# First attention of a fused block: four heads' weighted sums as four column tiles of TensorE, and shifted scores by key tile

## Chip, cores and metric

One core of one Trainium2 chip runs the whole program in one launch. The metric is device microseconds from start to end of an execution. Engines: TensorE (PE, with its weight loads PEld), VectorE (DVE), ScalarE (ACT), GpSimd (POOL) and SyncE (SP), which issues the loads.

## What is computed

Four steps over x of 8 x 512 x 256, each with a residual: a first attention (8 heads, latent queries, keys and values of width 32), a mixture of 32 experts, a second, causal attention (16 heads), and the mixture again. The change is inside the first attention:

```
c_q, c_kv = h W_DQ + b_DQ, h W_DKV + b_DKV          # width 32 each
q = [c_q W_UQ + b_UQ, c_q W_QR + b_QR]              # per head, 128 + 32
k = [c_kv W_UK + b_UK, h W_KR + b_KR]
attn = softmax(q k^T / sqrt(160)) ; o = attn v      # v from c_kv
x = x + o W_O + b_O
```

The kernel multiplies the weights of queries and keys together ahead of time, so that the scores of a head are one product over 98 rows, and the weighted sum is taken over the 32 latent values; W_UV and W_O are applied together in the next stage.

## The kernel before

The program is a row of stages with a barrier between each two: setup, `prepare_a` (latents of all 8 batches, kept in SBUF), `heads_a` (the stage that changes), `mix`, `experts`, `heads_b`, `mix`, `experts`, `collect`. Inside a stage each engine has its own program written out by hand, and semaphores hold them together. `pipeline` unrolls a ring of slots; `item(d)` in a slot is the head that began d slots ago, so a slot works on several heads at different steps.

`heads_a` goes over 64 heads (8 batches x 8). For one head:

- `key_stack` (TensorE, line 600): p_k = gt . kk, an fp32 product of 512 columns; `key_high` (ScalarE, 653) and `key_parts` (VectorE, 714) split it into high and low parts, kst.
- `scores` (607): for each of four query tiles, fp32r, 98 rows; `maximum` (VectorE, 719) takes the negative row maximum; `maximum_parts` (723, 725) splits it in two.
- `maximum_rows` (614): a 128-column product that turns the maxima into rows; ScalarE copies them into rows 96 to 99 of cm (674, four small copies).
- `shifted` (621): for each of four key tiles, kst^T . cm over 100 rows, which is the scores transposed and already less the maximum; ScalarE takes the exponential (660) into pt.
- `weighted` (629): for each key tile vt^T . pt, fp32, with 64 output columns: 32 values and 32 ones, so that the sums of the exponentials come along.
- `copied` (666, 668): ScalarE copies sums and values, 32 partitions each, into quarters of two tiles; once in four heads VectorE takes the reciprocal (703) and the product (708) into `ut`.

The banks p_s and p_t are double, p_k and p_m single. One slot of TensorE is key_stack, maximum_rows, and four times scores, weighted, shifted. SyncE loads kk, gt, cm and vt again for every head. GpSimd stores 32 pieces of zeros into the experts' input, one for every eight exponentials.

Of the kernel before, what the change touches and what calls it, by code (L numbers as in the profile page):

```python
# [18 lines left out]
F32 = mybir.dt.float32  # L19
# [7 lines left out]
P = 128  # L27
# [483 lines left out]
def heads_a(nc, C, T, L):  # L511

    R, RB = HA, 4  # L520
    FOUR = P // DC
    with ExitStack() as stack:
        sp = Space(nc, stack, "ha")
        cm = [sp.sb(f"cm{i}", [P, S], F32R) for i in range(RB)]
        kk = [sp.sb(f"kk{i}", [KKW, S]) for i in range(RB)]
        gt = [sp.sb(f"gt{i}", [KKW, P]) for i in range(RB)]
        vt = [sp.sb(f"vt{i}", [P, QT, 2 * DC]) for i in range(RB)]
        khi = [sp.sb(f"khi{i}", [P, S], F32R) for i in range(2)]
        kst = [sp.sb(f"kst{i}", [P, S], F32R) for i in range(RB)]
        nmax = [sp.sb(f"nmax{i}", [P, QT]) for i in range(RB)]  # L530
        mrow = [sp.sb(f"mrow{i}", [P, QT, P // QT], F32R) for i in range(RB)]
        pt = [sp.sb(f"pt{i}", [P, QT, S]) for i in range(2)]
        sums = [sp.sb(f"sums{i}", [P, S]) for i in range(2)]
        o = [sp.sb(f"o{i}", [P, S]) for i in range(2)]
        rec = sp.sb("rec", [P, S])
# [4 lines left out]
        p_o = [sp.ps(f"p_o{i}", [P, S]) for i in range(2)]  # L540
        p_k, p_m = (sp.ps(x, [P, S]) for x in ("p_k", "p_m"))
        keys_loaded = [sp.sem(f"keys_loaded{i}") for i in range(RB)]
        queries_loaded = [sp.sem(f"queries_loaded{i}") for i in range(RB)]
        k_psum = [sp.sem(f"k_psum{i}") for i in range(RB)]
        values_loaded = [sp.sem(f"values_loaded{i}") for i in range(RB)]
        last_shifted = [sp.sem(f"last_shifted{i}") for i in range(RB)]
        o_psum = [sp.sem(f"o_psum{i}") for i in range(RB)]
        (khi_ready, kst_ready, s_psum, max_done, mhi_done, mrow_ready, m_psum, cm_ready, t_psum, exp_done,
         sums_ready, o_copied, rec_done, u_done, one_ready) = (
            sp.sem(x) for x in ("khi_ready", "kst_ready", "s_psum", "max_done", "mhi_done", "mrow_ready",  # L550
                                "m_psum", "cm_ready", "t_psum", "exp_done", "sums_ready", "o_copied", "rec_done",
                                "u_done", "one_ready"))
# [14 lines left out]
        def buffer(x):  # L567
            return x.p % RB

        def before(x):  # L570

            return x.turn * (R // RB) + x.p // RB

        def four(x):
            return x.turn * (R // FOUR) + x.p // FOUR

        @block.sync
        def _(eng):
            with eng.Fori(0, B) as b:
                for h in range(HA):  # L580
                    i, used = h % RB, b * (R // RB) + h // RB

                    eng.wait_ge(k_psum[i], used)
                    eng.dma_start(kk[i][:], L.kk[:, b, :]).then_inc(keys_loaded[i], 16)
                    eng.dma_start(gt[i][:], C.gt[:, h, :]).then_inc(keys_loaded[i], 16)
                    wait_apart(eng, C, last_shifted[i], used)
                    eng.dma_start(cm[i][0:KS, :].bitcast(F32), L.cm[:, b, :].bitcast(F32)).then_inc(queries_loaded[i], 16)
                    eng.wait_ge(o_psum[i], used)
                    eng.dma_start(vt[i][:], L.vt[:, b, :, :]).then_inc(values_loaded[i], 16)
            for i in range(RB):  # L590
                eng.wait_ge(keys_loaded[i], 32 * NA // RB)
                eng.wait_ge(queries_loaded[i], 16 * NA // RB)
                eng.wait_ge(values_loaded[i], 16 * NA // RB)

        @block.tensor
        def _(eng):
            def key_stack(x):
                eng.wait_ge(keys_loaded[buffer(x)], (before(x) + 1) * 32)
# [3 lines left out]
            def scores(x, t):  # L602
                if t == 0:
                    eng.wait_ge(queries_loaded[buffer(x)], (before(x) + 1) * 16)
                    eng.wait_ge(kst_ready, x.n + 1)
                wait(eng, max_done, x.n * QT + (t - 1))
                eng.matmul(p_s[t % 2][:], cm[buffer(x)][0:KS, t * P:(t + 1) * P], kst[buffer(x)][0:KS, :],  # L607
                           start=True, stop=True).then_inc(s_psum, 1)

            def maximum_rows(x):  # L610

                eng.wait_ge(mrow_ready, x.n + 1)
                wait(eng, cm_ready, x.n * QT)
                eng.matmul(p_m[:, 0:P], mrow[buffer(x)][:].rearrange("p t r -> p (t r)"), C.identr[:],
                           start=True, stop=True).then_inc(m_psum, 1)

            def shifted(x, t):
                if t == 0:
                    eng.wait_ge(cm_ready, (x.n + 1) * QT)
                wait(eng, exp_done, x.n * QT + (t - 1))  # L620
                ins = eng.matmul(p_t[t % 2][:], kst[buffer(x)][0:KST, t * P:(t + 1) * P], cm[buffer(x)][0:KST, :], start=True, stop=True)  # L621
                ins.then_inc(last_shifted[buffer(x)] if t == QT - 1 else t_psum, 1)

            def weighted(x, t):
                if t == 0:
                    eng.wait_ge(values_loaded[buffer(x)], (before(x) + 1) * 16)
                    wait(eng, o_copied, x.n - 1)
                eng.wait_ge(exp_done, x.n * QT + (t + 1))
                ins = eng.matmul(p_o[x.p % 2][0:2 * DC, :], vt[buffer(x)][:, t, :], pt[x.p % 2][:, t, :], start=(t == 0), stop=(t == QT - 1))  # L629
                if t == QT - 1:  # L630
                    ins.then_inc(o_psum[buffer(x)], 1)

            def slot(u, item):
                if item(0):
                    key_stack(item(0))
                if item(2):
                    maximum_rows(item(2))
                for t in range(QT):
                    if item(1):
                        scores(item(1), t)  # L640
                    if item(3):
                        weighted(item(3), t)
                    if item(2):
                        shifted(item(2), t)

            pipeline(eng, NA, R, 5, slot)

        @block.scalar
        def _(eng):
            def key_high(x):  # L650
                eng.wait_ge(k_psum[buffer(x)], before(x) + 1)
# [3 lines left out]
            def exponentials(x, t):  # L655
                if t < QT - 1:
                    eng.wait_ge(t_psum, x.n * (QT - 1) + (t + 1))
                else:
                    eng.wait_ge(last_shifted[buffer(x)], before(x) + 1)
                eng.activation(pt[x.p % 2][:, t, :], p_t[t % 2][:], ACT.Exp, scale=SCALE_A).then_inc(exp_done, 1)  # L660

            def copied(x):
                i, place = x.p // FOUR % 2, slice(x.p % FOUR * DC, (x.p % FOUR + 1) * DC)
                eng.wait_ge(o_psum[buffer(x)], before(x) + 1)
                wait(eng, rec_done, four(x) - 1)
                eng.activation(sums[i][place, :], p_o[x.p % 2][DC:2 * DC, :], ACT.Copy).then_inc(sums_ready, 1)
                wait(eng, u_done, four(x) - 1)
                eng.activation(o[i][place, :], p_o[x.p % 2][0:DC, :], ACT.Copy).then_inc(o_copied, 1)

            def slot(u, item):  # L670
                if x := item(2):
                    eng.wait_ge(m_psum, x.n + 1)
                    for t in range(QT):
                        eng.activation(cm[buffer(x)][ROW_KB:KST, t * P:(t + 1) * P], p_m[t * DC:t * DC + KST - ROW_KB, 0:P],  # L674
                                       ACT.Copy).then_inc(cm_ready, 1)
                    exponentials(x, 0)
                if item(0):
                    key_high(item(0))
                if x := item(2):
                    exponentials(x, 1)  # L680
                if item(4):
                    copied(item(4))
                if x := item(2):
                    exponentials(x, 2)
                    exponentials(x, 3)

            pipeline(eng, NA, R, 5, slot)

        @block.vector
        def _(eng):  # L690
            eng.memset(one[:], 1.0).then_inc(one_ready, 1)
            eng.wait_ge(one_ready, 1)
            for i in range(RB):
                eng.memset(mrow[i][:].bitcast(F32), 0.0).then_inc(one_ready, 1)
            eng.wait_ge(one_ready, RB + 1)
            for i in range(RB):
# [1105 lines left out]
```

## Time and profile before

| | us |
|---|---|
| median of 3 runs | 3103.09 (3096.63 to 3104.45) |
| the profiled execution | 3101.32 |
| its span in the trace | 3099.7 |
| TensorE busy, mean granted clock | 2534.5 (82%), 0.907 |
| VectorE, ScalarE, GpSimd busy | 1680.0, 1309.6, 1276.8 |
| first key stack of `heads_a` to the end of its last product | 122.4 to 631.3 |

The busy shares are means over stages with different limits. The chain that ended last covers only the end of the span (POOL 3%), so the stage is read from views limited to it: busy time by stretch, the timeline, and instructions grouped by line. Matmuls are pipelined and their ends are modelled, so the distance from one start to the next is what an instruction costs.

### The profile page before, as it was taken

Reading aid. Unit: us, or ns where it says so; the run is one execution under the profiler, and the core shown is the slowest. Engines: PE = TensorE matmul, PEld = TensorE weight load, DVE = VectorE, ACT = ScalarE, POOL = GpSimd, SP = SyncE. Lnnn points to the kernel's source line nnn. Section 1 sums busy time; section 2 is a strip of 40 time slices with the busy share of each in tenths; the row PEclk is TensorE's granted clock in tenths of the full one; section 3 lists DMA queues with packets and bytes.
Section 4 is the critical chain, followed back from the end, with each engine's and each line's share of the span. In section 5 each row is a group of like instructions: output and inputs, shape, how many; then the busy total and the mean of one; then the engine's idle time right before and its main releaser. Section 6 shows DMA issues by size and latency. Waiting matters only on the chain. (4 is left out here: it accounts for less than half of the span.)

```text
span 3099.7 us, 49300 instructions
## 1 busy us (share of the span) xinstructions
PE 2534.5 (82%) x14956; PEld 1818.4 (59%) x14956; DVE 1680.0 (54%) x3676; ACT 1309.6 (42%) x3116; POOL 1276.8 (41%) x1450
## 2 busy tenths in 40 slices
PE   4799999967749999539999999999698859999400
PEld 2333333335449999526666666666576659999400
DVE  4556665658834444236666666665276734444223
ACT  1366666621115545315555555566211125455200
POOL 0100000016655556344545454533144555565576
PEclk8899999988879999769999999999899979999755
DMA  2133333212145555311111111100334145555243
GB/s 88 54 107 107 107 108 107 93 55 92 79 141 170 185 174 177 114 46 35 49 36 49 38 46 37 47 22 22 109 107 139 71 133 188 170 182 185 78 126 108
DMA packets 194292, 308.74 MB, mean 100 GB/s; under 512 B 20804, under 2 KB 133447, under 8 KB 194152
## 3 DMA queue, kind: packets, MB, share of 16 engines
q1 hardware_dynamic: 152648, 177.13, 17.7%
q0 software_dynamic: 41504, 129.86, 12.5%
q8 instruction: 74, 1.21, 0.2%
q14 instruction: 66, 0.54, 0.1%
HBM read 153.60 MB, written 117.44 MB: 87 GB/s over the span
## 5 line engine op out<-in xcount | busy, mean ns | idle before, releaser
L1451 POOL TENSOR_SCALAR hb_pr<-hb_pr,hb_rec 128x128 f32<-128x128 f32 (+3 forms) x512 | 262.7, 531 | 380.2 <-DVE hb_rec L1678 379.3
L1607 ACT ACTIVATE hb_pr<-hb_p_s,hb_nmax 128x128 f32<-128x128 f32 (+3 forms) x512 | 265.1, 526 | 244.9 <-DVE hb_nmax L1674 244.9
L629 PE MATMUL ha_p_o<-ha_pt,ha_vt 128*64 128x512 f32 x512 | 275.6, 621 | 0.0
L719 DVE TENSOR_REDUCE ha_nmax<-ha_p_s 128x1 f32<-128x512 f32 x256 | 174.3, 687 | 178.8 <-PE ha_p_s L607 177.3
L564 POOL DMA_DIRECT2D expert_in<-ha_zeros x32 | 28.1, 877 | 462.7 <-ACT ha_pt L660 447.4
L660 ACT ACTIVATE ha_pt<-ha_p_t 128x512 f32<-128x512 f32 x256 | 152.4, 595 | 139.6 <-PE ha_p_t L621 138.3
L1674 DVE TENSOR_REDUCE hb_nmax<-hb_p_s 128x2 f32<-128x256 f32 (+3 forms) x256 | 203.2, 818 | 7.6 <-PE hb_p_s L1526 3.5
L1539 PE MATMUL hb_p_t<-k_ident,hb_pr 128*128 128x128 f32 x1280 | 180.8, 281 | 26.0 <-POOL hb_pr L1451 17.8
L1539 PEld LDWEIGHTS hb_p_t<-k_ident,hb_pr 128*128 128x128 f32 x1280 | 142.8, 142 | 67.8 <-issue 29.5
L621 PEld LDWEIGHTS ha_p_t<-ha_cm,ha_kst 100*128 100x128 f32 x256 | 48.2, 188 | 210.3 <-ACT ha_pt L660 151.9
L907 POOL DMA_INDIRECT expert_in<-mb_h,mb_index x128 | 127.2, 994 | 80.3 <-DVE mb_index L832 41.3
L907 POOL DMA_INDIRECT expert_in<-ma_h,ma_index x128 | 126.0, 984 | 80.0 <-DVE ma_index L832 41.8
L1460 POOL DMA_INDIRECT hb_rows<-expert_out,hb_index x128 | 131.5, 1027 | 64.6 <-issue 45.9
L1551 PE MATMUL hb_p_o<-hb_pt,hb_v 128*64 128x512 f32 (+3 forms) x1024 | 155.7, 447 | 0.8 <-ACT hb_pt L1625 0.8
L1299 POOL DMA_INDIRECT c_rows<-expert_out,c_index x128 | 130.4, 1019 | 46.7 <-issue 40.7
L1223 DVE TENSOR_TENSOR eb_hid<-eb_act,eb_p 128x320 f32<-128x320 f32 x128 | 62.2, 486 | 130.5 <-ACT eb_act L1173 130.4
L1223 DVE TENSOR_TENSOR ea_hid<-ea_act,ea_p 128x320 f32<-128x320 f32 x128 | 62.1, 485 | 130.2 <-ACT ea_act L1173 130.1
L621 PE MATMUL ha_p_t<-ha_cm,ha_kst 100*128 100x512 f32 x256 | 128.8, 503 | 2.1 <-ACT ha_cm L674 1.9
L1258 POOL TENSOR_TENSOR ea_w_lo<-ea_w,ea_w_hi 128x512 fp32r<-128x512 f32 (+1 forms) x64 | 123.0, 1922 | 11.7 <-POOL ea_w_hi L1256 11.7
L1258 POOL TENSOR_TENSOR eb_w_lo<-eb_w,eb_w_hi 128x512 fp32r<-128x512 f32 (+1 forms) x64 | 122.6, 1916 | 11.7 <-POOL eb_w_hi L1256 11.7
L979 PE MATMUL mb_p_y<-mb_wo_t,mb_oT 128*128 128x256 f32 x512 | 121.3, 398 | 2.7 <-DVE mb_wo_t L922 2.7
L1104 PE MATMUL ea_p<-ea_xt_hi,ea_w_hi 128*128 128x320 f32 x512 | 120.2, 316 | 2.4 <-DVE ea_xt_lo L1234 2.4
(380 smaller groups left out, 6817.1 us busy)
## 6 DMA issues: line engine op xcount, KB each, us to landing
ea_w<-in_L_ffn_w SPq DMA_DIRECT2D x96, 256.0 KB
eb_w<-in_L_ffn_w SPq DMA_DIRECT2D x96, 256.0 KB
expert_in<-ha_zeros POOLq DMA_DIRECT2D x32, 640.0 KB, 4.3
ea_xin<-expert_in SPq DMA_DIRECT2D x32, 640.0 KB
expert_out<-ea_y POOLq DMA_DIRECT2D x32, 640.0 KB, 4.2
eb_xin<-expert_in SPq DMA_DIRECT2D x32, 640.0 KB
expert_out<-eb_y POOLq DMA_DIRECT2D x32, 640.0 KB, 4.0
heads_b_out<-hb_o SPq DMA_DIRECT2D x64, 256.0 KB, 2.0
```

The costliest lines, as they stand in the source:

```text
L621: ins = eng.matmul(p_t[t % 2][:], kst[buffer(x)][0:KST, t * P:(t + 1) * P], cm[buffer(x)][0:KST, :], start=True, stop=True)
L629: ins = eng.matmul(p_o[x.p % 2][0:2 * DC, :], vt[buffer(x)][:, t, :], pt[x.p % 2][:, t, :], start=(t == 0), stop=(t == QT - 1))
L660: eng.activation(pt[x.p % 2][:, t, :], p_t[t % 2][:], ACT.Exp, scale=SCALE_A).then_inc(exp_done, 1)
L719: eng.tensor_reduce(nmax[buffer(x)][:, t:t + 1], p_s[t % 2][:], AX, ALU.max, negate=True).then_inc(max_done, 1)
L907: eng.indirect_dma_start(T["xe"], bass.IndirectOffsetOnAxis(ap=M.index[x.p][:, k * QT + t:k * QT + t + 1], axis=0), h2[x.p][:, t, :], None ...
L1258: eng.tensor_tensor(parts[1][:], whole[:], parts[0][:].bitcast(F32), ALU.subtract).then_inc(done, 1)
L1451: ins = eng.tensor_scalar(pr[x.p % 2][:, h, part], pr[x.p % 2][:, h, part], rec[:, t, h:h + 1], 1.0, ALU.mult, ALU.mult)
L1460: eng.indirect_dma_start(rows[:, c, :], None, T["ye"], bass.IndirectOffsetOnAxis(ap=index[:, c:c + 1], axis=0), bounds_check=SLOTS, oob_is ...
L1539: ins = eng.transpose(p_t[:, h, at * P:(at + 1) * P], pr[x.p % 2][:, h, OFF[t] + s * P:OFF[t] + (s + 1) * P], C.ident[:])
L1551: ins = eng.matmul(p_o[h * DB:(h + 1) * DB, s * P:S], v[x.p // 4 % 2][:, s, at:at + DB], pt[x.p % 2][:, h, s, s * P:S], start=(s == 0), st ...
L1607: ins = eng.activation(pr[x.p % 2][:, h, part], p_s[t % 2][:, h, 0:(t + 1) * P], ACT.Exp, bias=nmax[:, t, h:h + 1], accum_out=sums[:, t, h ...
L1674: eng.tensor_reduce(nmax[:, t, :], p_s[t % 2][:, :, 0:(t + 1) * P], AX, ALU.max, negate=True).then_inc(max_done, 1)
```

## The change

Only `heads_a` changes. Heads are taken in fours (a ring of 16 slots, two batches). After the change the names and lines are: `key_stack` 601, `scores` 610, `maximum_rows` 617, `shifted` 626, `weighted` 634, `key_high` 673, `maximum_placed` 678, `exponential` 686, `copied` 692 and 694, `reciprocals` 731, `normalised` 737, `key_parts` 743, `maximum` 748, `maximum_parts` 752 and 754.

- `shifted` and `exponential` no longer do one head's four key tiles in a slot, but one key tile of four heads, in slots 5 to 8 after the four's first head.
- `weighted` (a slot later) multiplies a key tile of four heads into four column tiles of 32, once for the values (p_o) and once for the ones (p_sum).
- `copied` copies 128 partitions once for four heads; the reciprocal is taken in four quarters, one a slot, in place; the product comes in the fourth.
- kk, vt and the scores' cm (`cmb`) are loaded once a batch, gt is read where it lies, and each head has its own cm (96 rows) for the shifted scores, eight buffers.

```diff
-    R, RB = HA, 4
+    R, RB, RK = 2 * HA, 8, 4
     FOUR = P // DC
+    SHIFT, WEIGH, COPY, NORM = 5, 6, 6, 10
...
+        def stepped(item, u, first):
+            step = (u - first) % FOUR
+            return item(first + step), step
...
-                eng.matmul(p_k[:], gt[buffer(x)][:], kk[buffer(x)][:], start=True, stop=True).then_inc(k_psum[buffer(x)], 1)
+                eng.matmul(p_k[:], C.gt[:, x.p % HA, :], kk[c][:], start=True, stop=True).then_inc(k_psum, 1)
...
-            def shifted(x, t):
+            def shifted(x, t, h):
+                i = x.p % RB + h
                 if t == 0:
-                    eng.wait_ge(cm_ready, (x.n + 1) * QT)
-                wait(eng, exp_done, x.n * QT + (t - 1))
...
+                    eng.wait_ge(m_ready, (x.n + h + 1) * QT)
+                    eng.wait_ge(cm_loaded[i], (x.turn * 2 + (x.p // RB + 1)) * 16)
+                wait(eng, exp_done, four(x) * 16 + (t * FOUR + h - 1))
+                eng.matmul(p_t[h % 2][:], kst[i][0:KST, t * P:(t + 1) * P], cm[i][:], start=True, stop=True).then_inc(t_psum, 1)
...
-                eng.wait_ge(exp_done, x.n * QT + (t + 1))
-                ins = eng.matmul(p_o[x.p % 2][0:2 * DC, :], vt[buffer(x)][:, t, :], pt[x.p % 2][:, t, :], start=(t == 0), stop=(t == QT - 1))
...
+            def weighted(x, t, out, columns, copied, done):
...
+                eng.wait_ge(exp_done, four(x) * 16 + (t + 1) * FOUR)
+                for h in range(FOUR):
+                    ins = eng.matmul(out[h * DC:(h + 1) * DC, :], vt[x.p // HA][:, t, columns], pt[t % 2][:, h, :],
+                                     start=(t == 0), stop=(t == QT - 1), tile_position=(0, h * DC))
+                ins.then_inc(done, 1)
...
+            def exponential(x, t, h):
+                eng.wait_ge(t_psum, four(x) * 16 + (t * FOUR + h + 1))
+                if h == 0:
+                    wait(eng, ones_done, four(x) * QT + (t - 1))
+                    wait(eng, values_done, four(x) * QT + (t - 1))
+                eng.activation(pt[t % 2][:, h, :], p_t[h % 2][:], ACT.Exp, scale=SCALE_A).then_inc(exp_done, 1)
...
+                eng.activation(o[i][:], p_o[:], ACT.Copy).then_inc(o_copied, 1)
+                eng.wait_ge(ones_done, four(x) * QT + QT)
+                eng.activation(sums[i][:], p_sum[:], ACT.Copy).then_inc(sums_ready, 1)
...
+                columns = slice(part * P, (part + 1) * P)
+                part_sums = sums[x.p // FOUR % 2][:, columns]
+                eng.reciprocal(part_sums, part_sums).then_inc(rec_done, 1)
```

TensorE, one slot in the middle of `heads_a`, before (ha_p_k is the key stack, ha_p_m the maximum rows, ha_p_s scores, ha_p_o weighted, ha_p_t shifted; the last three come four times in all):

```order
L600 MATMUL ha_p_k<-ha_kk,ha_gt 128x512
L614 MATMUL ha_p_m<-k_identr,ha_mrow 128x128
L607 MATMUL ha_p_s<-ha_kst,ha_cm 128x512
L629 MATMUL ha_p_o<-ha_pt,ha_vt 64x512
L621 MATMUL ha_p_t<-ha_cm,ha_kst 128x512
```

TensorE, one whole slot of the change:

```order
L601 MATMUL ha_p_k<-ha_kk,a_gt 128x512
L626 MATMUL ha_p_t<-ha_cm,ha_kst 128x512
L610 MATMUL ha_p_s<-ha_kst,ha_cmb 128x512
L617 MATMUL ha_p_m<-k_identr,ha_mrow 128x128
L626 MATMUL ha_p_t<-ha_cm,ha_kst 128x512
L610 MATMUL ha_p_s<-ha_kst,ha_cmb 128x512
L634 MATMUL ha_p_o<-ha_pt,ha_vt 32x512 x4
L626 MATMUL ha_p_t<-ha_cm,ha_kst 128x512
L610 MATMUL ha_p_s<-ha_kst,ha_cmb 128x512
L634 MATMUL ha_p_sum<-ha_pt,ha_vt 32x512 x4
L626 MATMUL ha_p_t<-ha_cm,ha_kst 128x512
L610 MATMUL ha_p_s<-ha_kst,ha_cmb 128x512
```

The weighted products went from four places of one to two places of four, and the maximum rows stand behind a shifted and a scores product instead of right behind the key stack.

VectorE, one slot of the change, the one that ends with the product into `ut` (L748 is the maximum, L743 key_parts, L731 a quarter of the reciprocal, L752 and L754 the parts of the maximum, L737 the product):

```order
L748 TENSOR_REDUCE ha_nmax<-ha_p_s 128x1 x2
L743 SCALAR_TENSOR_TENSOR ha_kst<-ha_khi,a_lo_k,ha_p_k 128x512
L748 TENSOR_REDUCE ha_nmax<-ha_p_s 128x1
L731 RECIPROCAL ha_sums<-ha_sums 128x128
L748 TENSOR_REDUCE ha_nmax<-ha_p_s 128x1
L752 CAST ha_mrow<-ha_nmax 128x4
L754 TENSOR_TENSOR ha_mrow<-ha_nmax,ha_mrow 128x4
L737 TENSOR_TENSOR a_ut<-ha_o,ha_sums 128x512
```

Before, the whole reciprocal stood between the first and the second maximum of every fourth slot; now a quarter stands between the third and the fourth of every slot.

## Rows read from the trace of the kernel before

**Rows 1.** Busy time by stretch: us; busy (count) of each engine; granted clock; DMA share, GB/s.

```profile
118.00:149.00 31.00, 23.31 (x39) 9.05 (x40) 12.79 (x31) 8.38 (x19) 2.87 (x3) 0.61 0.32 98
149.00:600.00 451.00, 450.88 (x1120) 149.62 (x1119) 275.73 (x439) 299.62 (x649) 26.24 (x30) 1.00 0.35 109
```

**Rows 2.** Timeline of one head in the steady part: start, us, engine, line, operation.

```profile
404.23 0.50 PE L621 MATMUL ha_p_t<-ha_cm,ha_kst 100*128 100x512 f32 x1
404.57 0.40 PE L607 MATMUL ha_p_s<-ha_kst,ha_cm 98*128 98x512 f32 x1
404.77 0.60 ACT L660 ACTIVATE ha_pt<-ha_p_t 128x512 f32<-128x512 f32 x1 [0.59 <-PE ha_p_t L621]
404.90 1.07 PE L629 MATMUL ha_p_o<-ha_pt,ha_vt 128*64 128x512 f32 x2
405.90 0.50 PE L621 MATMUL ha_p_t<-ha_cm,ha_kst 100*128 100x512 f32 x1
...
409.56 1.02 PE L600 MATMUL ha_p_k<-ha_kk,ha_gt 65*128 65x512 f32 x2
410.48 0.45 PE L607 MATMUL ha_p_s<-ha_kst,ha_cm 98*128 98x512 f32 x1
```

**Rows 3.** The same timeline, weight load of the scores product at 404.57.

```profile
404.34 0.19 PEld L607 LDWEIGHTS ha_p_s<-ha_kst,ha_cm 98*128 98x128 f32 x1
```

**Rows 4.** Groups by line, 149 to 600 us: busy us, mean ns | idle before.

```profile
L719 DVE TENSOR_REDUCE ha_nmax<-ha_p_s 128x1 f32<-128x512 f32 x236 | 160.9, 687 | 162.4 <-PE ha_p_s L607 160.9
L703 DVE RECIPROCAL ha_rec<-ha_sums 128x512 f32<-128x512 f32 x14 | 46.8, 3342 | 0.0
L714 DVE SCALAR_TENSOR_TENSOR ha_kst<-ha_khi,a_lo_k,ha_p_k 128x512 fp32r<-128x512 f32 x59 | 43.9, 745 | 8.5 <-ACT ha_khi L653 8.5
L708 DVE TENSOR_TENSOR a_ut<-ha_o,ha_rec 128x512 f32 x14 | 9.7, 692 | 0.6
...
L660 ACT ACTIVATE ha_pt<-ha_p_t 128x512 f32<-128x512 f32 x236 | 140.5, 595 | 126.0 <-PE ha_p_t L621 124.9
L674 ACT ACTIVATE ha_cm<-ha_p_m 4x128 fp32r<-4x128 f32 x236 | 63.0, 267 | 23.4 <-PE ha_p_m L614 19.1
L653 ACT ACTIVATE ha_khi<-ha_p_k 128x512 fp32r<-128x512 f32 x59 | 34.9, 592 | 0.0
L666 ACT ACTIVATE ha_sums<-ha_p_o 32x512 f32<-32x512 f32 x59 | 34.6, 587 | 1.4
```

**Rows 5.** Setup: busy time of line 354 alone in two looks, then the timeline around it.

```profile
30.78:30.82 0.04, 0.04 (x4) 0.04 (x8) 1.00 0.00 0
31.02:31.06 0.04, 0.04 (x8) 0.04 (x4) 1.00 0.00 0
...
30.77 1.07 PE L354 MATMUL sa_pvo<-sa_wo,sa_uvt 128*32 128x256 f32 x16
31.77 3.72 PE L357 MATMUL sa_pbo<-sa_wo,sa_buv 128*128 128x256 f32 x16
```

**Rows 6.** Timeline of TensorE in the second attention: its weighted products and the next line.

```profile
1605.04 2.37 PE L1551 MATMUL hb_p_o<-hb_pt,hb_v 128*64 128x512 f32 x16
1607.34 0.73 PE L1487 MATMUL hb_p_j<-hb_wv_hi,hb_ht_hi 128*128 128x512 f32 x2
```

**Rows 7.** Timeline, from maxima to maximum rows; the head ending near 402 and the next.

```profile
400.66 1.28 DVE L719 TENSOR_REDUCE ha_nmax<-ha_p_s 128x1 f32<-128x512 f32 x2
402.18 0.17 DVE L725 TENSOR_TENSOR ha_mrow<-ha_nmax,ha_mrow 128x4 fp32r<-128x4 f32 x1
402.40 0.19 PEld L614 LDWEIGHTS ha_p_m<-k_identr,ha_mrow 128*128 128x128 f32 x1 [0.29 <-DVE ha_mrow L725]
...
407.90 0.39 PE L607 MATMUL ha_p_s<-ha_kst,ha_cm 98*128 98x512 f32 x1
409.26 0.17 DVE L725 TENSOR_TENSOR ha_mrow<-ha_nmax,ha_mrow 128x4 fp32r<-128x4 f32 x1
```

**Rows 8.** Timeline, first key stack and last product of the stage.

```profile
122.36 2.07 PE L600 MATMUL ha_p_k<-ha_kk,ha_gt 65*128 65x512 f32 x2 [5.24 <-DMA ha_gt<-a_gt]
630.65 0.69 DVE L708 TENSOR_TENSOR a_ut<-ha_o,ha_rec 128x512 f32<-128x512 f32 x1
```

More of the change, by code:

```diff
@@ L633, in slot @@
-            def slot(u, item):
[L634 to L646, printed above, removed]
+                    eng.wait_ge(m_ready, (x.n + h + 1) * QT)
@@ new lines, in slot @@
+            def slot(u, item):
+                to_shift, t = stepped(item, u, SHIFT)
+                to_weigh, w = stepped(item, u, WEIGH)
+                if x := item(0):
+                    key_stack(x)
+                if to_shift:
+                    shifted(to_shift, t, 0)
+                if x := item(1):
+                    scores(x, 0)
+                if x := item(2):
+                    maximum_rows(x)
+                if to_shift:
+                    shifted(to_shift, t, 1)
+                if x := item(1):
+                    scores(x, 1)
+                if to_weigh:
+                    weighted(to_weigh, w, p_o, slice(0, DC), o_copied, values_done)
+                if to_shift:
+                    shifted(to_shift, t, 2)
+                if x := item(1):
+                    scores(x, 2)
+                if to_weigh:
+                    weighted(to_weigh, w, p_sum, slice(DC, 2 * DC), sums_ready, ones_done)
+                if to_shift:
+                    shifted(to_shift, t, 3)
+                if x := item(1):
+                    scores(x, 3)
@@ L648, in _ @@
+            pipeline(eng, NA, R, NORM + FOUR - 1, slot)
         @block.scalar
@@ L650, in key_high, with maximum_placed @@
             def key_high(x):
-                eng.wait_ge(k_psum[buffer(x)], before(x) + 1)
+                eng.wait_ge(k_psum, x.n + 1)
                 wait(eng, kst_ready, x.n - 1)
                 eng.activation(khi[x.p % 2][:], p_k[:], ACT.Copy).then_inc(khi_ready, 1)
[L655 to L660, printed above, removed]
+            def maximum_placed(x):
+                eng.wait_ge(m_psum, x.n + 1)
+                for t in range(QT):
+                    eng.activation(cm[x.p % RB][ROW_KB:KST, t * P:(t + 1) * P], p_m[t * DC:t * DC + KST - ROW_KB, 0:P],
+                                   ACT.Copy).then_inc(m_ready, 1)
@@ L664, in copied @@
-                eng.wait_ge(o_psum[buffer(x)], before(x) + 1)
-                wait(eng, rec_done, four(x) - 1)
-                eng.activation(sums[i][place, :], p_o[x.p % 2][DC:2 * DC, :], ACT.Copy).then_inc(sums_ready, 1)
+                i = x.p // FOUR % 2
+                eng.wait_ge(values_done, four(x) * QT + QT)
                 wait(eng, u_done, four(x) - 1)
-                eng.activation(o[i][place, :], p_o[x.p % 2][0:DC, :], ACT.Copy).then_inc(o_copied, 1)
+                eng.activation(o[i][:], p_o[:], ACT.Copy).then_inc(o_copied, 1)
@@ L677, in slot @@
[L677 to L687, printed above, removed]
+                to_shift, t = stepped(item, u, SHIFT)
+                to_copy, w = stepped(item, u, COPY)
+                if to_shift:
+                    exponential(to_shift, t, 0)
@@ L689, in _ @@
+                if x := item(0):
+                    key_high(x)
+                if x := item(2):
+                    maximum_placed(x)
+                if to_shift:
+                    exponential(to_shift, t, 1)
+                    exponential(to_shift, t, 2)
+                if to_copy and w == QT - 1:
+                    copied(to_copy)
+                if to_shift:
+                    exponential(to_shift, t, 3)
+            pipeline(eng, NA, R, NORM + FOUR - 1, slot)
         @block.vector
```

157 lines of the change are left out of this document (76 added, 81 removed).

## The prediction, made before the changed kernel was run

> **What bounds the kernel now.** I first read the busy times by stretch. From 149 to 600 us, the steady part of the first attention, TensorE is busy 450.88 of 451 us at a granted clock of 1.00 (the 2.4 GHz level), VectorE 276 and ScalarE 300 [rows 1]. ScalarE works through 59 heads there [rows 4], so a head takes 451 / 59 = 7.64 us, and TensorE's own instructions set it: the waits charged to other engines lie beside TensorE's running matmuls.
>
> Then the timeline of TensorE, to see what a head is made of. A key tile is a shifted product, a scores product and a weighted product: 404.23 to 404.57 (0.34), to 404.90 (0.33), to 405.90 (1.00) [rows 2], together 1.67. The fp32 weighted product is two instructions ("x2"), the fp32r ones are one. Four key tiles are 6.68. The key stack and the maximum rows take from 409.56 to 410.48, 0.92 [rows 2]. The sum, 7.60, explains the 7.64.
>
> In the 0.34, the weights of scores begin to load 0.11 after those of shifted [rows 3]: a shifted product that comes after a weighted one has its load in the open. So an fp32r product of 512 columns next to another costs 0.34 - 0.11 = 0.23. The maximum rows, 128 columns, are then 0.06 of the 0.92, and the key stack, an fp32 product, 0.86 or two instructions of 0.43.
>
> **The change, part by part.**
>
> *Weighted sum.* Before, each head has four products of 64 output columns (values and ones) per pass, 1.00 each. After, a slot holds two groups of four products of 32 columns, one column tile for each head: four groups' worth of work for four heads is spread over four slots, two groups a slot. What is a group of four worth at 512 columns? The nearest row is in the setup: L354 multiplies eight fp32 products of 256 columns into four column tiles (16 instructions). Four of them are under way within 0.04 us, and in the second look eight, four ending and four beginning [rows 5]. They take 1.00 us from start to the next line's start (30.77 to 31.77), where L357, 16 full-width instructions of 256 columns, is busy 3.72 [rows 5]. Two rounds of 256 columns stream as much as one group of 512, so a group is 1.00. The second attention, with two tiles of 64 columns, has 16 instructions over 2 x 1280 columns in 1605.04 to 1607.34, 2.30, which is 0.92 per 512 columns [rows 6]. I take 1.00. The ends are 0.92 and, by the ratio of busy times in the setup, 3.72 / 1.07 = 3.5 in place of 4 [rows 5], 4 x 0.86 / 3.5 + 0.14 = 1.12 (0.14 is what a single product costs over its stream, 1.00 - 0.86).
>
> The Trainium skill ("TensorE: Matmul & The Clock Gate", Part 3, measured speedup) has 2.38x for three column tiles and 3.07x for four row tiles; by 3.07x a group would be an estimated 1.26 us and the kernel, with 126 groups on the path, about 2994. The trace disagrees for this shape: 3.5x [rows 5].
>
> *A slot on TensorE after.* Key stack and maximum rows 0.92; shifted, scores, shifted, scores at full width in a row, 4 x 0.23 = 0.92; then twice [group, shifted, scores], which is a key tile of before, 2 x 1.67 = 3.34. Sum 5.18, against 7.60.
>
> *A wait that is now bare.* The maximum rows of a head need VectorE's last maximum. From the start of the fourth scores product (407.90) to the end of VectorE's second part (409.26 + 0.17 = 409.43) is 1.53; TensorE's load starts 0.05 after it (402.35 to 402.40) [rows 7], plus 0.11 of load: 1.69. In the new order only the rest of that product, the key stack and two products lie between: 0.23 + 0.86 + 0.23 + 0.23 = 1.55. TensorE stands 0.14: 5.32.
>
> *VectorE.* Four maxima of 0.687, one key part of 0.745, two small ones of 0.17 with gaps (0.42), a quarter of the reciprocal, and a product of 0.692 in one slot of four [rows 4]. The quarter (128 of 512 columns) has no row: 3.342 / 4 = 0.84 if all of it scales, 0.95 if 0.17, a small VectorE instruction, is fixed. I take 0.95. Sum 5.04 on average, under 5.32, but tight: the quarter stands between the third and fourth maximum, whose inputs come 1.67 apart, and 0.687 + 0.95 = 1.64. It is just hidden. In the slot after the product VectorE begins about 0.5 late, still lags 0.23 at the fourth maximum and passes that to the maximum rows: 0.06 a slot on average. I take a slot of **5.35**.
>
> *ScalarE.* 4 x 0.595, 4 x 0.267, 0.592 and two full-size copies per four heads (2 x 0.6 / 4; before, 2 x 0.587 per head) [rows 4]: 4.34 a slot, no bound. The four small copies now stand ahead of the second exponential, and the fourth shifted product waits for that one: first exponential at 0.86 + 0.54 = 1.4 us of the slot (404.23 to 404.77) [rows 2], key high to 2.6, copies to 3.7, second exponential to 4.3; the shifted product comes at 4.75. Cover 0.4; if it is gone, it is TensorE that waits. In the slot with the big copies the fourth exponential ends at 6.7, and the next slot's second shifted product, which needs its bank, comes at 5.35 + 1.52 = 6.87: cover 0.2.
>
> *Loads.* SyncE issues four loads a head now (256), afterwards 64 + 3 x 8 = 88, and about half the bytes. Each is waited for four slots (21 us) after it is issued; nothing. GpSimd's 32 zero stores are paced by exponentials, one per two heads, 10.7 us apart instead of 15.3; nothing waits for them but the end of the stage.
>
> *Fill.* The first key stack loses the load of gt (0.8): 121.6 instead of 122.36 [rows 8]. Four slots more pass before the first weighted group, with TensorE half idle, and in such a stretch (118 to 149 us, PE 23.3 of 31) the clock granted is 0.61 [rows 1]. VectorE needs 4.0 in such a slot; at the low clock the chain product, maximum, product makes it about 5. I take 3.5 + 4 x 5 + 5.5, and 3 for the time until the clock is back: 32.
>
> *Steady.* Slots 6 to 63: 58 x 5.35 = 310.3.
>
> *Tail.* Slots without a key stack (5.3, 4.9), three with only exponentials and groups (3.3 each), the last groups 1.9, the copy 0.85, four reciprocal quarters (3.5, now one after the other), the product 0.7: 27.
>
> The last product ends at 121.6 + 32 + 310.3 + 27 = 490.9, before at 630.65 + 0.69 = 631.34 [rows 8]. Gain 140.4. The stages after it are not touched and begin behind a barrier. The profiled execution took 3101.3 (span 3099.7), so 2961; the median of the runs shown is 1.8 higher, which I leave aside.
>
> **The rivals.**
>
> 1. *Tiles overlap only in neighbouring pairs.* An fp32 product is two instructions for the same tile [rows 2]. If TensorE starts strictly in program order, the second head's first half can start only with the first head's second half: a group is five halves of 0.43 and 0.14 around them, 2.28 instead of 1.00. Two groups in each of 58 slots and five of the tail, 126 x 1.28 = 161: 3122, slower than before. It decides from a group of 1.00 + 140.4 / 126 = 2.11 us upwards. For it: the pair in the second attention alone could be read so. Against it: four instructions running within 0.04 us in the setup, and 1.00 us for all sixteen [rows 5]. One after the other altogether, the case that the change doesn't do what it says, would be four times 0.86: 126 x 2.6 = 328, 3289; the same rows speak against it.
>
> The Trainium skill ("TensorE: Matmul & The Clock Gate", Part 3, what overlaps) says that matmuls start and end in strict program order, which would give this rival's time; the trace's four simultaneous starts disagree.
>
> 2. *VectorE sets the slot.* If the quarter reciprocal is dearer than 0.95 or every wake-up of VectorE shows, its 5.04 and eight of 0.05 [rows 7] make 5.44, with the late slots 5.65: 58 x 0.3 = 17, 2978. For it: only 0.03 of cover. Against it: where maxima queue, two take 1.28, 0.64 each [rows 7].
>
> 3. *The clock.* TensorE waits now, and in the fill it has 1.2 GHz in part. Were the grant 0.85 in the steady part, the streamed 4.4 us of a slot would be 0.8 longer: 46, 3007. Against it: it idles 0.2 of 5.35, not a quarter of the time as in the fill.
>
> **How the numbers follow.** Forecast as worked out, 0.80; rival 2, 0.10; a clock or a group between, 0.06; rival 1, 0.04. About 0.3% (9 us) can be told from no change here. All but rival 1 are faster: 0.95 faster, 0.04 slower, 0.01 same. Range: the slot between 5.15 (no stall, group 0.92) and 5.7, that is -12 and +20, with 7 for fill and tail on either side: 2942 to 2988; it takes in rival 2 and leaves out rivals 1 and 3.
>
> **What would show it.** Right: groups of 32 columns with four instructions side by side and 1.0 us until the next shifted product; slots of 5.3 with TensorE's idle time ahead of the maximum rows, put down to VectorE; granted clock 1.00 from some 155 us on; the first attention ending near 491. Wrong: a group near 2 us or more (rival 1), VectorE without idle time (rival 2), a grant under 1.00 in the steady part (rival 3), a fill much over 32 us.

## The result, and the profile after

The changed kernel takes 2964.99 us (median; 2957.4 to 2968.36), the kernel before 3100.64 in the same comparison: 135.7 us less, a ratio of 0.956 (95% interval 0.9535 to 0.9583). The forecast was 2961.0 in 2942 to 2988. The profiled execution took 2957.4, its span is 2955.6.

Busy time by stretch of the kernel after (us; busy and count of PE, PEld, DVE, ACT, POOL; granted clock; DMA share and GB/s):

```profile
118.00:149.00 31.00, 25.52 (x41) 12.15 (x42) 18.06 (x39) 9.74 (x26) 2.27 (x3) 0.54 0.32 98
149.00:160.00 11.00, 11.00 (x44) 4.19 (x43) 6.51 (x13) 6.13 (x15) 0.88 (x1) 0.75 0.05 17
160.00:440.00 280.00, 278.62 (x1404) 108.11 (x1404) 242.99 (x426) 210.72 (x493) 22.74 (x26) 1.00 0.34 108
```

TensorE is still busy nearly throughout and at the full clock, as in [rows 1], but VectorE, 61% busy before (276 of 451), is now at 87%. A slot has 27 TensorE instructions, so 1404 of them are 52.0 slots: 5.385 us a slot, where a head took 7.64.

Groups by line of the kernel after, 160 to 440 us (busy us, mean ns | idle before):

```profile
L748 DVE TENSOR_REDUCE ha_nmax<-ha_p_s 128x1 f32<-128x512 f32 x208 | 142.5, 691 | 30.4 <-PE ha_p_s L610 24.8
L731 DVE RECIPROCAL ha_sums<-ha_sums 128x128 f32<-128x128 f32 x49 | 46.2, 943 | 0.0
...
L617 PEld LDWEIGHTS ha_p_m<-k_identr,ha_mrow 128*128 128x128 f32 x52 | 9.7, 186 | 15.8 <-DVE ha_mrow L754 14.7 <-issue 1.1
```

The maxima cost what they did in [rows 4]; the quarter of the reciprocal, which had no row before, takes 0.943. The only wait of TensorE that VectorE ends is the one ahead of the maximum rows.

One slot of the kernel after, from the timeline of all engines (start, us, engine, line, operation):

```profile
302.20 1.02 PE L601 MATMUL ha_p_k<-ha_kk,a_gt 65*128 65x512 f32 x2
...
302.66 0.80 PE L626 MATMUL ha_p_t<-ha_cm,ha_kst 100*128 100x512 f32 x1
...
303.34 0.17 DVE L754 TENSOR_TENSOR ha_mrow<-ha_nmax,ha_mrow 128x4 fp32r<-128x4 f32 x1
...
303.56 0.19 PEld L617 LDWEIGHTS ha_p_m<-k_identr,ha_mrow 128*128 128x128 f32 x1 [0.30 <-DVE ha_mrow L754]
...
303.72 0.45 PE L626 MATMUL ha_p_t<-ha_cm,ha_kst 100*128 100x512 f32 x1
...
304.34 1.06 PE L634 MATMUL ha_p_o<-ha_pt,ha_vt 128*32 128x512 f32 x8
...
305.34 0.50 PE L626 MATMUL ha_p_t<-ha_cm,ha_kst 100*128 100x512 f32 x1
...
306.01 1.06 PE L634 MATMUL ha_p_sum<-ha_pt,ha_vt 128*32 128x512 f32 x8
...
306.78 0.95 DVE L731 RECIPROCAL ha_sums<-ha_sums 128x128 f32<-128x128 f32 x1
307.00 0.50 PE L626 MATMUL ha_p_t<-ha_cm,ha_kst 100*128 100x512 f32 x1
...
307.34 0.39 PE L610 MATMUL ha_p_s<-ha_kst,ha_cmb 98*128 98x512 f32 x1
...
307.57 1.02 PE L601 MATMUL ha_p_k<-ha_kk,a_gt 65*128 65x512 f32 x2
...
307.77 0.69 DVE L748 TENSOR_REDUCE ha_nmax<-ha_p_s 128x1 f32<-128x512 f32 x1
```

The slot is 302.20 to 307.57, 5.37. Each group of eight instructions ("x8", four products of two) takes 1.00 to the next line's start: 304.34 to 305.34, and 306.01 to 307.00. VectorE's last part of the maxima ends at 303.51, and the load of the maximum rows starts at 303.56: that is the bare wait. The quarter of the reciprocal runs 306.78 to 307.73, and the fourth maximum starts at 307.77, 0.43 after its scores product, as it does where it waits for nothing else: the quarter is just hidden.

How many of the group's instructions run at a time, in two stretches of 0.04 us, line 634 alone (busy and count of PE, then of PEld):

```profile
304.34:304.38 0.04, 0.04 (x4) 0.04 (x6) 1.00 0.00 0
304.78:304.82 0.04, 0.04 (x8) 0.00 (x0) 1.00 0.00 0
```

Four start together and the second four follow them, as in [rows 5].

The edges of the stage, and one of the two slots that are much longer than the others (timeline):

```profile
120.51 1.22 PE L601 MATMUL ha_p_k<-ha_kk,a_gt 65*128 65x512 f32 x1 [4.21 <-DMA ha_kk<-l_kk]
...
290.63 1.02 PE L601 MATMUL ha_p_k<-ha_kk,a_gt 65*128 65x512 f32 x2
...
293.36 0.60 ACT L686 ACTIVATE ha_pt<-ha_p_t 128x512 f32<-128x512 f32 x1 [2.16 <-PE ha_p_t L626]
...
296.86 1.02 PE L601 MATMUL ha_p_k<-ha_kk,a_gt 65*128 65x512 f32 x2
...
492.76 0.69 DVE L737 TENSOR_TENSOR a_ut<-ha_o,ha_sums 128x512 f32<-128x512 f32 x1
```

The last product ends at 493.45, before at 631.34 [rows 8]: 137.9 us earlier. The two profiled executions differ by 143.9; the other 6.0 come after the stage, in code that the change doesn't touch, and aren't in the difference of the medians.

### The profile page after: what moved, and what is told of

Its sections match the earlier page's. It is cut to its first block and busy times, and to the rows that moved or that the text cites. A ratio compares the mean times of both kernels' runs of the same rounds, so it can differ in the third digit from the quotient of the medians.

```text
span 2955.6 us, 50034 instructions
## 1 busy us (share of the span) xinstructions
PE 2391.2 (81%) x15468; PEld 1790.7 (61%) x15468; DVE 1681.2 (57%) x3724; ACT 1245.4 (42%) x3020; POOL 1277.8 (43%) x1450
## 5 line engine op out<-in xcount | busy, mean ns | idle before, releaser
L748 DVE TENSOR_REDUCE ha_nmax<-ha_p_s 128x1 f32<-128x512 f32 x256 | 174.9, 690 | 46.5 <-PE ha_p_s L610 40.2
L626 PE MATMUL ha_p_t<-ha_cm,ha_kst 100*128 100x512 f32 x256 | 143.4, 562 | 3.5 <-ACT ha_pt L686 3.4
L1351 DVE SCALAR_TENSOR_TENSOR k_x<-c_rows,c_weight,k_x 128x256 f32 (+1 forms) x128 | 53.5, 480 | 125.2 <-DMA c_rows<-expert_out,c_index 121.6
```

The source lines that it names most:

```text
L626: eng.matmul(p_t[h % 2][:], kst[i][0:KST, t * P:(t + 1) * P], cm[i][:], start=True, stop=True).then_inc(t_psum, 1)
L748: eng.tensor_reduce(nmax[x.p % RK][:, t:t + 1], p_s[t % 2][:], AX, ALU.max, negate=True).then_inc(max_done, 1)
```

## The experiments

The kernels ran in three groups (e0 to e3; e4, e5, e6 and e2b; e7), each on one chip beside the kernel before, whose medians were 3095.67, 3100.74 and 3095.93. Differences are between medians; the ratios, each to the kernel before of the same group, can be compared across the groups. The changed kernel itself, run again (e0), took 2964.6 (2963.89 to 2966.62; ratio 0.9574, 0.9555 to 0.9593), its last product starting at 492.45. "A slot" below is 280 us (160 to 440) over the count of TensorE's instructions there by 27.

> The changed kernel once more, unaltered, so that the others of this job have it beside them on the same chip. Theory (TensorE's 5.18 us of work and a stall of 0.14 to 0.20 ahead of the maximum rows make the slot): ratio to the kernel before 0.956, 2957 to 2968 us, slot 5.35 to 5.40.

**The tiles alone (e4).**

```diff
-                    ins = eng.matmul(out[h * DC:(h + 1) * DC, :], vt[x.p // HA][:, t, columns], pt[t % 2][:, h, :],
-                                     start=(t == 0), stop=(t == QT - 1), tile_position=(0, h * DC))
+                    ins = eng.matmul(out[0:DC, :], vt[x.p // HA][:, t, columns], pt[t % 2][:, h, :],
+                                     start=(t == 0 and h == 0), stop=(t == QT - 1 and h == FOUR - 1), tile_position=(0, 0))
...
+            eng.memset(p_o[:], 1.0)
+            eng.memset(p_sum[:], 1.0)
```

> The changed kernel with all four heads' weighted products written into one column tile, the first, one after the other, instead of into four; the outputs of the other three heads are left out. Theory (the four column tiles run side by side, and that is where the gain comes from): a group is 4 x 0.86 + 0.14 = 3.58 us instead of 1.00, 126 groups on the path, 126 x 2.58 = 325 us more, about 3290. Rival (the gain comes from the new order and fewer loads, the tiles matter little): a group stays near 1 us, under 3050.

One execution: 3289.39. The two banks are filled with ones at the start of the stage, as three quarters of them are no longer written. Timeline of TensorE in e4:

```profile
300.90 3.62 PE L634 MATMUL ha_p_o<-ha_pt,ha_vt 128*32 128x512 f32 x8
304.45 0.50 PE L626 MATMUL ha_p_t<-ha_cm,ha_kst 100*128 100x512 f32 x1
```

The group takes 3.55 instead of 1.00; 126 x 2.55 = 321 of the 324 us measured. With the same loads and the same order but no packing the change would be a loss of 189 us, so the gain stands on the four tiles running side by side, at 3.55x. But e4 is not the kernel before without packing: this order takes values and ones in separate products, 7.10 a slot unpacked, where the kernel before took both in one, 4.00 a head. Of the 2.42 between the 7.60 and the 5.18 of the forecast, 2.00 is the groups and 0.42 the two shifted and scores products that no longer stand behind a weighted one.

**Two products in a row for the same tile (e5, on e2 below).**

```diff
...
                 for h in range(FOUR):
-                    ins = eng.matmul(out[h * DC:(h + 1) * DC, :], vt[x.p // HA][:, t, columns], pt[t % 2][:, h, :],
-                                     start=(t == 0), stop=(t == QT - 1), tile_position=(0, h * DC))
-                ins.then_inc(done, 1)
+                    for out, columns, done in ((p_o, slice(0, DC), values_done), (p_sum, slice(DC, 2 * DC), ones_done)):
+                        ins = eng.matmul(out[h * DC:(h + 1) * DC, :], vt[x.p // HA][:, t, columns], pt[t % 2][:, h, :],
+                                         start=(t == 0), stop=(t == QT - 1), tile_position=(0, h * DC))
+                        if h == FOUR - 1:
+                            ins.then_inc(done, 1)
...
```

> The version with both groups in a row, with values and ones now interleaved by head, so that two products in a row, four instructions, go to the same tile before the next tile's come. Theory (each tile takes its own instructions as they come, whatever stands between): a tile's four instructions still take 4 x 0.43 = 1.72, the time stays at 2944 within 10. Rival (instructions start strictly in program order): the next tile's first can only start with the tile's fourth, 13 halves of 0.43 = 5.6 instead of 1.72, 3.9 more in each of some 62 slots, about 3180. Between (only a few instructions are looked ahead): 2 to 4 halves more a slot, 3000 to 3050.

2943.04 (2940.94 to 2945.16; ratio 0.9499, 0.9485 to 0.9514): as e2, 2943.81. Timeline of TensorE in e5, and a stretch of 0.04 us, line 636 alone:

```profile
299.70 1.09 PE L636 MATMUL ha_p_o<-ha_pt,ha_vt 128*32 128x512 f32 x8
300.58 1.06 PE L636 MATMUL ha_p_sum<-ha_pt,ha_vt 128*32 128x512 f32 x8
301.58 0.50 PE L626 MATMUL ha_p_t<-ha_cm,ha_kst 100*128 100x512 f32 x1
```

```profile
299.72:299.76 0.04, 0.04 (x4) 0.04 (x7) 1.00 0.00 0
```

All sixteen take 1.88. Four run from the start, all of them of the values (ha_p_o), although in the source each tile's four instructions stand together, so that the fourth tile's first is the thirteenth: the 13 halves in a row of the rival, 5.6 us, are not there. By these rows each tile takes its own instructions as they come. That the compiled program keeps the order of the source was not looked at; but the first four start over 0.04 us here and over 0.02 in e2, as they would with twice as many instructions between them. The Trainium skill ("TensorE: Matmul & The Clock Gate", Part 3, The mechanism, what overlaps) has matmuls start and end in strict program order; for fp32 products in different column tiles these rows disagree.

**The bare wait (e1).** The maximum rows move behind the second scores product.

```diff
-                if x := item(2):
-                    maximum_rows(x)
                 if to_shift:
                     shifted(to_shift, t, 1)
                 if x := item(1):
                     scores(x, 1)
+                if x := item(2):
+                    maximum_rows(x)
```

> The maximum rows move behind the second scores product, so that TensorE has two more products (0.46 us) to do before it needs VectorE's last maximum. Theory (the stall is bare TensorE time): the stall of 0.14 to 0.20 us goes in 58 slots, 8 to 12 us less than the changed kernel, slot 5.2; ScalarE's small copies still start behind its key high, so nothing else moves. Rival (VectorE sets the slot, and the stall only shows it): the wait comes back at a scores product that needs its bank, no change within 3 us.

2956.38 (2953.25 to 2957.87; ratio 0.9544, 0.9524 to 0.9563): 8.2 less than e0, at the low end of what was expected. Timeline of e1:

```profile
299.46 1.02 PE L601 MATMUL ha_p_k<-ha_kk,a_gt 65*128 65x512 f32 x2
...
300.59 0.17 DVE L754 TENSOR_TENSOR ha_mrow<-ha_nmax,ha_mrow 128x4 fp32r<-128x4 f32 x1
...
301.02 0.19 PEld L617 LDWEIGHTS ha_p_m<-k_identr,ha_mrow 128*128 128x128 f32 x1
...
304.64 1.02 PE L601 MATMUL ha_p_k<-ha_kk,a_gt 65*128 65x512 f32 x2
```

The load of the maximum rows stands 0.26 behind VectorE's last part (300.76) and waits for nothing. The slot is 5.18, the forecast's sum of TensorE's work; with the wait it is 5.35, so the wait is 0.17. VectorE's order is the same as in the changed kernel and the slot is shorter, so VectorE did not set it.

**Both groups in a row (e2, on e1),** with the quarter of the reciprocal ahead of the third maximum.

```diff
                     weighted(to_weigh, w, p_o, slice(0, DC), o_copied, values_done)
+                    weighted(to_weigh, w, p_sum, slice(DC, 2 * DC), sums_ready, ones_done)
...
-                if to_weigh:
-                    weighted(to_weigh, w, p_sum, slice(DC, 2 * DC), sums_ready, ones_done)
...
-                if x := item(1):
-                    maximum(x, 2)
                 if to_norm:
                     reciprocals(to_norm, part)
                 if x := item(1):
+                    maximum(x, 2)
                     maximum(x, 3)
```

> On top of the later maximum rows, the ones group follows the values group at once (one entry into and one exit from the column tiles per slot instead of two), and VectorE's quarter reciprocal goes ahead of the third maximum. Theory: of the 0.35 us that a group costs TensorE beyond streaming (0.10 going in, 0.14 around it, 0.11 for the bare weight load behind it) one is saved, TensorE's work falls to about 4.85, and then VectorE's 5.04 us sets the slot: 5.05 to 5.15, 13 to 18 us less than the changed kernel. Rival (VectorE sets it already): 0 to 3 us less. Rival (entering and leaving costs nothing by itself): the same as with the later rows alone.

2943.81 (2942.2 to 2947.14; ratio 0.9508, 0.9488 to 0.9528): 20.8 less than e0, 3 more than expected. It beats both kernels. Timeline of TensorE in e2, and further on a place of a longer slot, with ScalarE:

```profile
301.00 1.07 PE L634 MATMUL ha_p_o<-ha_pt,ha_vt 128*32 128x512 f32 x8
...
301.88 1.04 PE L634 MATMUL ha_p_sum<-ha_pt,ha_vt 128*32 128x512 f32 x8
...
302.85 0.50 PE L626 MATMUL ha_p_t<-ha_cm,ha_kst 100*128 100x512 f32 x1
...
314.69 1.11 ACT L685 ACTIVATE ha_pt<-ha_p_t 128x512 f32<-128x512 f32 x2
...
314.90 0.39 PE L610 MATMUL ha_p_s<-ha_kst,ha_cmb 98*128 98x512 f32 x1
...
315.36 0.19 PEld L626 LDWEIGHTS ha_p_t<-ha_cm,ha_kst 100*128 100x128 f32 x1 [0.49 <-ACT ha_pt L685]
```

The second group starts 0.88 after the first, 2 x 0.44; the two take 1.85, where apart they take 2.00 and expose one more load of a shifted product (0.11). So a slot should be 5.18 - 0.26 = 4.92, and most are (301.00 to 305.93 is one, 4.93); one in four takes 5.17 (313.82 to 318.99). That is the slot in which ScalarE makes the two copies of 128 partitions: its exponentials come later, and the second shifted product, which needs one of them, starts at 315.36, 0.46 after the scores product ahead of it (314.90), where 0.23 is usual. So it is ScalarE, and not VectorE, that adds the 0.24 there. The expectation had VectorE's 5.04 set the slot; most slots are shorter than that, and TensorE waits for a maximum 0.5 us in all (the scores row of e2 under e2b), so the 5.04 was too high. The mean is 1510 instructions, 5.01, where e1 has 1454, 5.20: 58 x 0.19 = 11 of the 12.6 between them.

**The same with the quarter back between the third and fourth maximum (e2b).**

```diff
+                if x := item(1):
+                    maximum(x, 2)
                 if to_norm:
                     reciprocals(to_norm, part)
                 if x := item(1):
-                    maximum(x, 2)
                     maximum(x, 3)
```

> The version with both groups in a row, but the quarter of the reciprocal back between the third and the fourth maximum. There the third and fourth scores now come 0.7 us apart instead of 1.67, so the quarter of 0.94 is no longer hidden and delays the fourth maximum and, through it, the maximum rows. Theory (VectorE's order decides): the slot goes from 5.0 to some 5.5 to 5.7, 30 to 40 us more than with the quarter ahead of the third maximum, 2975 to 2985. Rival (with the maximum rows placed late there is cover enough): same as that version, 2944 within 6.

2972.65 (2966.05 to 2973.53; ratio 0.9594, 0.9579 to 0.9608): 28.8 more than e2, 29.6 more than e5 beside it, just under the 30 to 40 expected. Groups by line, 160 to 440 us, of e2b and then of e2, weight loads of the scores and of the maximum rows:

```profile
L610 PEld LDWEIGHTS ha_p_s<-ha_kst,ha_cmb 98*128 98x128 f32 x204 | 38.5, 189 | 35.9 <-DVE ha_nmax L747 20.3 <-issue 12.3
...
L617 PEld LDWEIGHTS ha_p_m<-k_identr,ha_mrow 128*128 128x128 f32 x51 | 9.5, 187 | 13.6 <-DVE ha_mrow L753 12.4 <-issue 0.9
```

```profile
L610 PEld LDWEIGHTS ha_p_s<-ha_kst,ha_cmb 98*128 98x128 f32 x223 | 42.3, 190 | 15.8 <-issue 12.8 <-DVE ha_nmax L747 0.5
...
L617 PEld LDWEIGHTS ha_p_m<-k_identr,ha_mrow 128*128 128x128 f32 x56 | 10.7, 191 | 2.6
```

The third and fourth scores come 0.54 apart there (303.76 and 304.30), so the quarter puts the fourth maximum off. TensorE then waits for VectorE in two places: scores, whose bank the late maximum still reads (20.3 us, in e2 0.5), and the maximum rows (12.4, in e2 none), although they stand late; the first of the two was not in the expectation. The slot is 1385 instructions, 5.46: the forecast's second rival in its effect, brought about by one change of VectorE's order, on a VectorE that does the same work as in e2.

**The whole reciprocal in one slot (e3, on the changed kernel).**

```diff
-                columns = slice(part * P, (part + 1) * P)
-                part_sums = sums[x.p // FOUR % 2][:, columns]
-                eng.reciprocal(part_sums, part_sums).then_inc(rec_done, 1)
+                    whole_sums = sums[x.p // FOUR % 2][:]
+                    eng.reciprocal(whole_sums, whole_sums).then_inc(rec_done, QT)
```

> The reciprocal of four heads is taken whole (3.34 us) in one slot, between the third and the fourth maximum, instead of a quarter (0.94) in each. Theory (a slot hides at most about 0.95 us there): VectorE has 4.0 + 3.34 = 7.3 us in a slot of 5.35, 2.0 us late once in four heads, 16 x 2.0 = 32 us more than the changed kernel, 2990 to 3000. Rival (TensorE alone sets the pace and VectorE has room, as before the change, where the whole reciprocal cost nothing): no change within 3 us.

3022.62 (3018.35 to 3031.14; ratio 0.9768, 0.9742 to 0.9794): 58 more than e0, nearly twice what was expected. Timeline of TensorE in e3 ahead of the maximum rows, then busy time and granted clock in steps of 2 us:

```profile
303.10 0.39 PE L610 MATMUL ha_p_s<-ha_kst,ha_cmb 98*128 98x512 f32 x1
305.51 0.47 PE L617 MATMUL ha_p_m<-k_identr,ha_mrow 128*128 128x128 f32 x1 [2.02 <-DVE ha_mrow L753]
```

```profile
304.00:306.00 2.00, 0.49 (x2) 0.49 (x3) 1.93 (x5) 0.52 (x2) 0.20 (x1) 0.70 0.63 219
306.00:308.00 2.00, 2.00 (x10) 0.43 (x10) 1.10 (x3) 1.67 (x5) 0.00 (x0) 0.50 0.33 113
...
310.00:312.00 2.00, 2.00 (x9) 0.37 (x10) 0.69 (x1) 0.17 (x1) 0.00 (x0) 0.59 0.00 0
312.00:314.00 2.00, 2.00 (x8) 1.05 (x8) 1.03 (x3) 0.60 (x1) 0.00 (x0) 1.00 0.01 4
```

TensorE stands 2.02, and the granted clock then falls to 0.50, the 1.2 GHz level, for some 6 us although it is busy again. Over 160 to 440 it is 0.92, where the changed kernel has 1.00. But the clock does not fall after every such wait. The wait before this one is as long and ends at 281.95:

```profile
280.00:282.00 2.00, 0.05 (x1) 0.06 (x1) 1.93 (x5) 0.95 (x2) 0.63 (x1) 1.00 0.41 141
282.00:284.00 2.00, 2.00 (x12) 0.79 (x13) 1.68 (x3) 1.59 (x5) 0.00 (x0) 1.00 0.54 186
...
286.00:288.00 2.00, 2.00 (x8) 0.94 (x6) 1.55 (x4) 1.15 (x3) 0.00 (x0) 1.00 0.00 0
```

e3 has fourteen such waits, each of 2.01 to 2.09; after ten of them the grant is 0.50 for a time, after four (ending at 206.81, 281.95, 384.21 and 486.59) it stays at 1.00. Of the thirteen slots with a key stack that hold one, four take 7.5 (the clock stays), four 9.0 and five 10.3 to 10.4 (it falls for a shorter or a longer time). What sets the four waits apart these runs do not show. The next kernel tells the two parts of the loss apart.

**The wait filled with useless products (e7, on e3).**

```diff
+                if (x := item(1)) and item(NORM) and (u - NORM) % FOUR == 1:
+                    for _ in range(11):
+                        eng.matmul(p_m[:, P:S], kst[x.p % RB][0:KS, 0:P], kst[x.p % RB][0:KS, P:S], start=True, stop=True)
                 if x := item(2):
                     maximum_rows(x)
```

> The version with the whole reciprocal in one slot, which took 58 us more than the changed kernel where 32 were expected. In its trace TensorE stands 2.02 us ahead of the maximum rows once in four slots, and the granted clock then is 0.50 for some 6 us. Here eleven products of 384 columns, whose results nobody reads, are put into that wait; no part of the result is left out. Theory (about half of the 58 us is the wait itself, 15 x 2.0 = 30, and the rest is the clock that falls after it): the clock stays at 1.00 and the time goes to 2990 to 3000. Rival (the whole loss is waiting, the clock is only a record of it): the time stays at 3022 within 6, or grows by what the added products overrun.

2992.28 (2987.56 to 2994.88; ratio 0.966, 0.9644 to 0.9676): 30.3 less than e3, with more work. Timeline of TensorE in e7, and its busy time and clock from 160 to 440:

```profile
299.66 2.07 PE L649 MATMUL ha_p_m<-ha_kst 98*128 98x384 f32 x11
301.83 0.33 PE L617 MATMUL ha_p_m<-k_identr,ha_mrow 128*128 128x128 f32 x1
```

```profile
160.00:440.00 280.00, 277.18 (x1404) 120.13 (x1403) 216.78 (x355) 193.84 (x452) 21.00 (x24) 1.00 0.31 101
```

The clock stays at 1.00. Against e0 the wait alone costs 27.7 (30 expected), and the other 30.3 of e3's 58 were the clock. By the three profiled executions, whose last products start at 492.45, 546.16 and 525.99, it is 33.5 and 20.2: about half each, within what these runs can tell. e3 itself says the same: its four slots that keep the clock take 7.5, as all of these slots do in e7 (7.50 to 7.57), and what its other nine take beyond that, 4 x 1.5 and 5 x 2.8, is 20. The Trainium skill ("TensorE: Matmul & The Clock Gate", Part 1, HAM oscillation) describes a kernel that loses the clock in every turn of a loop by waiting in it; the trace agrees for ten of e3's fourteen waits, and not for the other four.

**The loads (e6, on the kernel before).** gt is read where it lies.

```diff
-                    eng.dma_start(gt[i][:], C.gt[:, h, :]).then_inc(keys_loaded[i], 16)
...
-                eng.matmul(p_k[:], gt[buffer(x)][:], kk[buffer(x)][:], start=True, stop=True).then_inc(k_psum[buffer(x)], 1)
+                eng.matmul(p_k[:], C.gt[:, x.p, :], kk[buffer(x)][:], start=True, stop=True).then_inc(k_psum[buffer(x)], 1)
```

> The kernel before with one part of the change alone: gt is read where it lies and its 64 loads go. Theory (loads of the steady part are hidden, only the first one is waited for): 0.8 us at the first key stack, 3095 of 3096, no difference that can be told. Rival (the transfers and SyncE's issues cost something in each head): 0.1 to 0.3 us a head, 6 to 20 us less.

3097.58 against 3100.74, a ratio of 0.9994 (0.9985 to 1.0003): no difference that can be told. The rival's 6 to 20 us are excluded. Of the fewer loads this tries one in four, gt.

## Why the prediction was right, and which of its steps missed

- **Group of four tiles, 1.00.** Measured 1.00, with four instructions from the start; the end of 1.12, and the rivals from 2.11 upwards, are out. Unpacked, the forecast had 3289, and e4 took 3289.39; that the two agree so closely is chance, as the group was 2.55 dearer and not 2.6, on 2965 and not 2961.
- **Slot of work, 5.18.** 5.18 in e1, where nothing waits.
- **Bare wait, 0.14; late slots, 0.06; together 5.35.** The slot is right: 49 of the 56 slots between 156.74 and 458.30 lie from 5.33 to 5.37. Its parts were not, and that they gave 5.35 is luck: 5.18, 0.14 and 0.06 add up to 5.38, and 5.35 was taken without a reason given. The wait is 0.17 (by e1), and the same with the product and without: from the start of the slot to the maximum rows it is 1.36 in the slot shown, which holds the product, and 1.36 (307.57 to 308.93) in the next. The lateness that the product brings is caught up before the fourth maximum, which waits for its scores; the step that let it pass on to the next maximum rows is wrong.
- **Quarter of the reciprocal, 0.95, just hidden.** 0.943, and hidden with 0.04 to spare in the slot shown. In e2b, where the cover is gone, it costs 28.8 us.
- **Loads cost nothing.** Tried for gt alone, by e6, where no cost was seen; of the others it is argued from TensorE's being busy 278.6 of 280 us.
- **Fill.** The first key stack came at 120.5 (forecast 121.6), the seventh 28.4 later (32). But the slot that begins there still has 1.2 GHz for most of its length (the grant is 0.75 from 149 to 160) and takes 7.86 (148.88 to 156.74) instead of 5.35: 36.2 for the two, against 37.4.
- **Steady, 58 x 5.35.** After that slot 56 take 458.30 - 156.74 = 301.6, 5.385 each and not 5.35. Two of them, at 290.63 and 377.12, take 6.23 and 6.30; 16 slots, one turn of the ring, lie between. In the one shown, ScalarE stands idle for 2.16 before its exponential, where it usually does for about 0.86. This step was not in the sum; it is 1.8 us.
- **Tail, 27.** From the end of the last slot with a key stack (458.30 + 5.4) to 493.45 it is 29.8. It was sized too small.
- **End of the stage, 490.9.** 493.45: start and fill together (28.4 against 32, and 1.1 earlier) gave 4.7 back, the first slot at the low clock, the turns of the ring and the rest of the steady part took 4.5, the tail 2.8. That these errors nearly cancel is luck. The gain up to the end of the stage is 137.9 and not 140.4, which makes 2963.4 of the forecast's 2961; the other 1.6 up to the median lie within the spread of its four executions, 11 us.
- **Rivals.** Pairs or program order: refuted by the stretches of 0.04 us and by e5. VectorE: not the bound, as e1 shows (its order did not change there, and the slot fell to TensorE's sum); but e2b shows it near. Its price was mis-added: 5.44 and 0.06 for the late slots are 5.50, not 5.65. Clock: 1.00; but e3 shows that it was not far either, since most waits of 2 us brought it down.

## What to carry to other kernels

A packing is worth what its tiles overlap: read it from a place in the same trace that already has nearly the shape, as the setup's sixteen instructions here, and the rest of the sum is counting. Where TensorE is made so short that another engine lies just under it, the order on that engine decides: work out, for each long instruction, between which two inputs it stands and how far apart these come, and do it again after every move (28.8 us for one swap). A wait of TensorE of some 2 us can cost more than its length, here about twice it on the mean of the runs, as the clock falls after most of them: spread long work of the engine that it waits for, and where that can't be done, look at the granted clock in steps of 2 us before the wait is priced.

## What the runs showed of the hardware that was not expected

- After ten of fourteen waits of 2.01 to 2.09 us in otherwise full stretches the granted clock was 0.50 for a time, for some 6 us in the one shown, and after four it stayed at 1.00; products of no use in the waits kept it at 1.00 throughout and made the kernel 30.3 us faster.
- Four instructions in a row for one column tile did not hold back the other three tiles: 1.88 us for sixteen, in either order (1.85).
- A group that follows another starts 0.88 after it; one that is followed by a full-width product holds it off for 1.00.
- At two turns of the ring, 16 slots apart, ScalarE started its exponential 1.3 us later than in the slots around (an idle time of 2.16 in place of 0.86), and the slot was 0.9 longer. In the kernel before no head between 160 and 400 us that the timeline shows takes over 7.74. The same two turns are the long ones in every run of the new order but e4, whose slots of 10.5 leave room for them. The profile has two transfers of the instruction queue there (between 291 and 294.5); between 233 and 632 us the kernel before has none, the changed one 17 between 233 and 492. Whether these, the branch back or something else holds ScalarE up was not tried.
